# Attention and mixture-of-experts layer: weight load, zero stores, moments and final gathers placed anew

## What was changed

The list of items changes in five ways. The loads and sums of the moments of each chunk (`LA`), the reciprocal roots on GpSimd (`LP`, for chunk 0, chunks 1 to 3 and chunks 4 to 7) and the normalization (`LB`) become separate items. The zeros are stored by ScalarE's DMA queue at the start, and so are the transposed chunks as soon as ScalarE has copied them. The load of the next chunk's `xnT` and of unit 1's stacks comes after chunk 3's transposes. The load of the second layer's weights stands at tile 58 instead of with the last scatter item (tile 43). The final stage has two items: `XG`, from tile 292 on in steps of 12 (the load of `z_d` and the gathers), and `XC`, nine tiles later (sums and store); the last chunk's load of x and its sums come after the last tile. Items of the unit before (`BD`, `RV`, output projection) move by three to four tiles, and each block load (`FX`) comes two tiles earlier.

```diff
@@ -33,7 +33,8 @@
 NW = 4
 LV = 3
 FFN_AT, FFN_STEP = 3 * NK + 6, 11
-XC_AT, XC_STEP = 12 * NK + 6, 12
+XC_AT, XC_STEP = 12 * NK + 4, 12
+BS = 4
 POOL_SET = 1
 WQ = [384, 512]
 
@@ -74,42 +75,44 @@
         its.extend([y for n in names for y in (("M", n), ("D", n))])
 
     def burst_start(q):
+        n = BS * q
         if held:
             its.append(("D", held.pop()))
-        its.append(("FR", q))
-        its.extend([("M", f"h{n}") for n in range(4 * q, min(4 * q + 3, NBLK))])
+        if n % 4 == 0:
+            its.append(("FR", n // 4))
+        its.extend([("M", f"h{i}") for i in range(n, min(n + min(BS, 3), NBLK))])
 
     def burst(q):
-        n = 4 * q
+        n = BS * q
         order = [("D", "h", 0), ("M", "y", 0), ("D", "h", 1), ("M", "h", 3), ("D", "h", 2), ("M", "y", 1), ("D", "y", 0), ("D", "h", 3),
                  ("M", "y", 2), ("D", "y", 1), ("M", "fT", 1), ("M", "y", 3), ("D", "fT", 1), ("D", "y", 2), ("D", "y", 3)]
         for what, head, i in order:
             if head == "fT":
-                if q + 1 < NQ:
-                    its.append((what, f"fT{q + 1}"))
-            elif n + i < NBLK:
+                if (n + BS) % 4 == 0 and (n + BS) // 4 < NQ:
+                    its.append((what, f"fT{(n + BS) // 4}"))
+            elif i < BS and n + i < NBLK:
                 its.append((what, f"{head}{n + i}"))
                 if what == "D" and head == "y" and n + i + NW < NBLK:
                     its.append(("FL", n + i + NW))
 
-    its.extend([("L", 0), ("M", "xT0"), ("D", "xT0"), ("GT", 0)])
+    its.extend([("LA", 0), ("LP", 0, 1), ("LB", 0), ("M", "xT0"), ("D", "xT0"), ("GT", 0)])
     both("k0", "ks0")
-    its.append(("SK", 0))
-    its.append(("L", 1))
+    its.extend([("SK", 0), ("LA", 1), ("LA", 2), ("LA", 3)])
+    its.extend([("M", "v0"), ("D", "v0")])
     both("q0", "qs0")
-    its.append(("SQ", 0))
-    its.append(("L", 2))
-    both("v0")
+    its.extend([("SQ", 0), ("LP", 1, 4)])
+    its.extend([("LA", 4), ("LA", 5), ("LA", 6), ("LA", 7), ("LP", 4, 8)])
     both("qr0", "qr1", "qr2", "qr3")
     its.extend([("SB", 0), ("LS", 0), ("LS", 1), ("LS", 2), ("VZ", 0), ("VZ", 1)])
     for c in range(1, B):
-        its.extend(([("L", c)] if c > 2 else []) + [("M", f"xT{c}"), ("D", f"xT{c}"), ("GT", c)])
-    its.extend([("LS", 3), ("LS", 4), ("LS", 5), ("LX", 1), ("Z",)])
+        its.extend([("LB", c), ("M", f"xT{c}"), ("D", f"xT{c}"), ("GT", c)])
+        if c == 3:
+            its.extend([("LX", 1), ("LS", 3), ("LS", 4), ("LS", 5)])
     route = {1: 0, 3: 1, 5: 2, 7: 3, 9: 4, 11: 5}
     bursts = {}
-    for q in range(NQ):
+    for q in range((NBLK + BS - 1) // BS):
         p = FFN_AT + FFN_STEP * q
-        bursts[p + (p % NK == 10)] = q
+        bursts[p + (p % NK == 14)] = q
     last = NK * U
     late = []
     for p in range(last + LT + LV + 1):
@@ -151,11 +154,11 @@
             if b < B:
                 side.extend(projections(b))
                 due.extend([(p + 8, ("SK", b)), (p + 18, ("SQ", b)), (p + 20, ("SB", b))])
-        if k == 9 and u:
+        if k == 12 and u:
             its.append(("BD", u - 1))
-        if k == 10 and u:
+        if k == 14 and u:
             its.extend([("RV", u - 1), ("M", f"rs{u - 1}"), ("D", f"rs{u - 1}")])
-        if k == 12 and u and u % 2 == 0:
+        if k == 16 and u and u % 2 == 0:
             side.extend([f"o{u // 2 - 1}"])
         if p in route:
             if route[p] == 3:
@@ -163,18 +166,21 @@
             its.append(("RT", route[p]))
         if 12 <= p < 44:
             its.append(("SC", p - 12))
+        if p == 58:
+            its.append(("W2",))
         if p == 60:
             its.extend([("FX", 0)] + [("FL", i) for i in range(NW)])
             both("fT0")
             its.append(("FX", 1))
-        if p - 6 in bursts and bursts[p - 6] + 2 < NQ:
-            its.append(("FX", bursts[p - 6] + 2))
+        if p - 4 in bursts and BS * bursts[p - 4] % 4 == 4 - BS and (BS * bursts[p - 4]) // 4 + 2 < NQ:
+            its.append(("FX", (BS * bursts[p - 4]) // 4 + 2))
         if p >= XC_AT and (p - XC_AT) % XC_STEP == 0 and (p - XC_AT) // XC_STEP < B:
-            b = (p - XC_AT) // XC_STEP
-            its.extend(([("XB", b)] if b == B - 1 else []) + [("XC", b)])
+            its.append(("XG", (p - XC_AT) // XC_STEP))
+        if p - 9 >= XC_AT and (p - 9 - XC_AT) % XC_STEP == 0 and (p - 9 - XC_AT) // XC_STEP < B - 1:
+            its.append(("XC", (p - 9 - XC_AT) // XC_STEP))
         if p not in bursts:
             step()
-    its.extend([("RS", U - 1), ("BD", U - 1), ("RV", U - 1)])
+    its.extend([("XB", B - 1), ("XC", B - 1), ("RS", U - 1), ("BD", U - 1), ("RV", U - 1)])
     both(f"rs{U - 1}", f"o{B - 1}")
     return its
 
@@ -216,10 +222,10 @@
         id_s = sb("id_s", [128, 128])
         ones_s = sb("ones_s", [128, 128])
         iota_s = sb("iota_s", [128, E + 32 + 72 + 1])
-        half_s, eps_s = sb("half_s", [128, NI]), sb("eps_s", [128, NI])
-
-        st_s, mv_s = sb("st_s", [128, NI, 6]), sb("mv_s", [128, NI, 2])
-        ve_s, rstd_s = sb("ve_s", [128, NI]), sb("rstd_s", [128, NI])
+        half_s, eps_s = sb("half_s", [128, NT]), sb("eps_s", [128, NT])
+
+        st_s, mv_s = sb("st_s", [128, NI, 6]), sb("mv_s", [128, NT, 2])
+        ve_s, rstd_s = sb("ve_s", [128, NT]), sb("rstd_s", [128, NT])
         xnT = sb("xnT", [128, L])
         rot_a, rot_b = (sb(n, [128, L]) for n in ("rot_a", "rot_b"))
         rot = sb("rot", [128, L])
@@ -358,9 +364,9 @@
                 sp.dma_start((dst if dst is lower_s else dst[:, :]), src).then_inc(consts, 16)
             for c in range(1, B):
                 sp.dma_start(x_s[c], x_v[c]).then_inc(x_in[c], 16)
-                if c in (1, 2):
+                if c in (3, 7):
                     for a in range(A):
-                        sp.dma_start(bias_rows(c - 1, a), window[C * a:C * a + C]).then_inc(scratch_init[c - 1], 16)
+                        sp.dma_start(bias_rows(c // 7, a), window[C * a:C * a + C]).then_inc(scratch_init[c // 7], 16)
 
             def store_parts(b, i):
                 sp.wait_ge(parts_ready[i], b + 1)
@@ -415,21 +421,13 @@
                     sp.wait_ge(m_filled[n % NM], n // NM + 1)
                     sp.wait_ge(vT_ready, b)
                     sp.dma_start(xnT[:, :], xnT_d[b]).then_inc(xnT_in, 16)
-                elif x_[0] == "SC" and x_[1] == NT - 1:
+                elif x_[0] == "W2":
                     sp.wait_ge(scattered, 16 * 2 * NT)
                     sp.wait_ge(m_filled[turns[f"xT{B - 1}"] % NM], turns[f"xT{B - 1}"] // NM + 1)
                     sp.dma_start(w2_s[:, :], w2).then_inc(w2_in, 16)
-                elif x_[0] == "Z":
-                    sp.wait_ge(zero_ready, 1)
-                    for i in range(NZ):
-                        sp.dma_start(xg_d.rearrange("(p r) d -> p (r d)", p=128)[:, 1024 * i:1024 * i + 1024],
-                                     band[:, :, :].rearrange("p r g -> p (r g)")).then_inc(zeroed, 16)
                 elif x_[0] == "D":
                     head, n = split(x_[1])
-                    if head == "xT" and n > 0:
-                        sp.wait_ge(gT_ready, n + 1)
-                        sp.dma_start(xnT_d[n], stage[n]).then_inc(xnT_out[n], 16)
-                    elif head == "o":
+                    if head == "o":
                         sp.wait_ge(z_ready, n + 1)
                         if n < B - 1:
                             sp.dma_start(z_d[n].rearrange("p (t d) -> p t d", t=NI), xb[:, :, :]).then_inc(z_out, 16)
@@ -479,13 +477,15 @@
                     b = x_[1]
                     after(sp, z_out, 16 * b)
                     sp.dma_start(xb[:, :, :], x_v[b]).then_inc(xb_in, 16)
-                elif x_[0] == "XC" and x_[1] < B - 1:
+                elif x_[0] == "XG" and x_[1] < B - 1:
                     b = x_[1]
                     if b < 3:
                         sp.wait_ge(y_out, 16 * NQ)
                     after(sp, out_done, 16 * (b - 2))
                     sp.wait_ge(z_out, 16 * (b + 1))
                     sp.dma_start(zb[b % 3], z_d[b].rearrange("p (t d) -> p t d", t=NI)).then_inc(zb_in[b % 3], 16)
+                elif x_[0] == "XC" and x_[1] < B - 1:
+                    b = x_[1]
                     sp.wait_ge(zchain, 8 * (b + 1))
                     sp.dma_start(out_v[b], zb[b % 3]).then_inc(out_done, 16)
             sp.wait_ge(out_done, 16 * B)
@@ -495,7 +495,11 @@
             nc.gpsimd.memset(eps_s[:, :], EPS_LN)
             nc.gpsimd.memset(half_s[:, :], -0.5)
             nc.gpsimd.memset(ones_s[:, :], 1.0).then_inc(pool_set, 1)
-            pool.wait_ge(pool_set, 1)
+            nc.gpsimd.memset(band[:, :, :], 0.0).then_inc(zero_ready, 1)
+            nc.gpsimd.memset(P[0][:, 0:C], 0.0)
+            nc.gpsimd.memset(P[0][:, WQ[0]:WQ[0] + C], 0.0).then_inc(pool_set, 1)
+            pool.wait_ge(pool_set, 2)
+            pool.wait_ge(zero_ready, 1)
 
             def rotate(b, i):
```

(43 more changed lines are left out.)

## What the kernel has to compute

```python
xn = layernorm(x)                                  # over 128 features
q, k, v = rotary(xn @ w_q.T) / sqrt(8), rotary(xn @ w_k.T), xn @ w_v.T     # 16 heads of 8
rel = rel_emb[clip(key - query, -32, 32) + 32]
scores = q @ k.T + einsum('bhqd,qkd->bhqk', q, rel)
attn = softmax(where(causal, scores, -1e18))
ctx = attn @ v + einsum('bhqk,qkd->bhqd', attn, rel)
att_out = ctx @ w_o.T
P = softmax(xn @ Wg)                               # 8 experts, the best 2 kept and renormalized
h_e = gelu(xn @ W1[e] + b1[e]);  y_e = h_e @ W2[e] + b2[e]                 # 128 -> 512 -> 128
x = x + att_out + sum_e P_norm[e] * y_e
```

## The kernel as it stood

| | before |
|---|---|
| median of 3 runs | 948.71 us (940.54 to 950.84) |
| profiled execution | 946.61 us, span 944.8 us |
| mean granted TensorE clock | 0.823 |
| busy share of the span: TensorE, VectorE, ScalarE, GpSimd | 67%, 55%, 47%, 35% |
| TensorE busy, 240 to 740 us (five windows of 100 us) | 78.09 to 83.02 us each |
| TensorE busy, 162 to 206 us | 6.53 us |

### Its profile

The page is one execution under the profiler, slowest core; times in us unless marked ns, Lnnn a source line. Parts: engine busy times, 40 slices in busy tenths (PEclk is TensorE's granted clock), DMA queues, the critical chain, the costliest instruction groups (busy, mean ns, idle before and its releaser), DMA issues. The chain is left out here.

```text
span 944.8 us, 25582 instructions
## 1 busy us (share of the span) xinstructions
PE 633.5 (67%) x10380; PEld 447.6 (47%) x10380; DVE 522.6 (55%) x1199; ACT 445.1 (47%) x1410; POOL 327.2 (35%) x321
## 2 busy tenths in 40 slices
PE   4474477115888797887858778788887574546454
PEld 2352344002666476665746547566574353234232
DVE  2355877014765665554555565565558746666773
ACT  0221255012667476665556646666575434333340
POOL 2721477734221442124221243213503354343420
PEclk9756697657899899798998999999997786666676
DMA  8479157157497676584677667785667546756422
GB/s 243 134 178 279 54 153 177 47 143 184 112 213 155 175 189 181 149 186 104 153 192 146 164 146 172 198 186 133 172 156 150 125 120 160 157 118 157 111 66 45
DMA packets 206532, 143.61 MB, mean 152 GB/s; under 512 B 142992, under 2 KB 181008, under 8 KB 204112
## 3 DMA queue, kind: packets, MB, share of 16 engines
q1 hardware_dynamic: 196640, 110.17, 49.0%
q0 software_dynamic: 9776, 31.81, 12.0%
HBM read 90.82 MB, written 53.28 MB: 153 GB/s over the span
## 5 line engine op out<-in xcount | busy, mean ns | idle before, releaser
L631 ACT ACTIVATE P<-S,nmax 128x160 f32<-128x160 f32 (+15 forms) x512 | 246.2, 486 | 352.4 <-DVE nmax L761 189.4
L954 PE MATMUL S<-kst,qst 72*32 72x32 bf16 (+15 forms) x2048 | 150.5, 316 | 162.2 <-ACT P L631 158.6
L782 DVE STREAM_TRANSPOSE PT<-P 128x320 f32<-128x320 f32 (+11 forms) x384 | 207.7, 541 | 50.0 <-ACT P L631 47.6
L962 PE MATMUL S<-bias_s,id_s 128*32 128x64 f32 (+1 forms) x3072 | 192.5, 328 | 2.4 <-issue 2.3
L954 PEld LDWEIGHTS S<-kst,qst 72*32 72x32 bf16 x2048 | 56.4, 102 | 268.4 <-ACT P L631 214.2
L761 DVE TENSOR_REDUCE nmax<-S 128x1 f32<-128x288 f32 (+7 forms) x256 | 140.5, 549 | 60.0 <-PE S L962 57.6
L555 POOL DMA_INDIRECT ffn<-in_w1x,widx x71 | 67.6, 952 | 256.4 <-DVE ffn L839 248.8
L962 PEld LDWEIGHTS S<-bias_s,id_s 128*32 128x32 f32 x3072 | 105.8, 123 | 17.8 <-issue 7.6
L610 ACT ACTIVATE ffn<-M,ffn 128x128 f32<-128x128 f32 x284 | 80.9, 368 | 44.1 <-PE M L935 39.7
L631 ACT ACTIVATION_READ_ACCUMULATOR P<-S,nmax 128x1 f32 x512 | 100.5, 196 | 0.0
L935 PE MATMUL M<-w_s,ffn 128*128 x568 | 76.9, 284 | 24.0 <-ACTq L613 23.9
(11 more groups left out here) (122 smaller groups left out, 635.4 us busy)
## 6 DMA issues: line engine op xcount, KB each, us to landing
bias_s<-bias_d SPq DMA_DIRECT2D x64, 264.0 KB, 6.2
near_d<-P SPq DMA_DIRECT2D x128, 128.0 KB
qst<-part_q SPq DMA_DIRECT2D x48, 192.0 KB
kst<-part_k SPq DMA_DIRECT2D x48, 192.0 KB
bias_d<-qr_s SPq DMA_DIRECT2D x16, 528.0 KB
band<-near_d SPq DMA_DIRECT2D x64, 128.0 KB
xg_d<-band SPq DMA_DIRECT2D x9, 512.0 KB, 14.2
ffn<-xg_d SPq DMA_DIRECT2D x18, 256.0 KB, 6.4
```

Of the source, the lines that this page charges most:

```text
L631: ins = nc.scalar.activation(P[Q % 2][:, base:base + n], S[s % NS][:, 256 * o:256 * o + n], ACT.Exp, bias=nmax[:, s % NS, g:g + 1], accum_ ...
L782: nc.vector.transpose(dst, src).then_inc(t_done, 1)
L954: mm(m[C * a:C * a + C, 256 * o:256 * o + n], qst[i][0:KS, 2 * a + g, C * j:C * j + C], kst[i][0:KS, 2 * a + g, 0:n], start=(o == 0), stop ...
L962: last = mm(dst, id_s[:, C * a:C * a + C], near, start=False, stop=True, skip_group_check=True)
```

## Measured

Faster: a run takes 8.6% less time than it did.

The changed kernel took 864.39 us (median of 4 runs, 861.41 to 867.86) against 946.13 us (median of 4) before: a ratio of 0.9139 with a 95% interval of 0.9074 to 0.9205, or 82 us less.

The account below looks back on a forecast made before the run. Bound taken: one in-order chain of 384 score tiles, where engine waits outlasting three score buffers add to the end. Gains of 13 + 17 + 30 + 2 = 62 us give 887, with an allowance for moving waits 889 us, range 866 to 914.

Parts of the forecast that it names:

- The stretch in the middle hardly changes: Between 230 and 740 us, with TensorE 80% busy: hardly any change, no gain expected.
- The final stage gives about 30 us: VectorE's waits before the sums (z_d 25.9, gathers 9.6, xb 2.7 us): loads nine tiles ahead remove most of the first two.
- The cost at the end: Last chunk's load and sums after the last tile: some 6 us, with about as much freed where they stood before.
- The weights' load at tile 58 gives 17 us: At the scatters: six to eight tiles pass during them and the first block load follows the weights at once; about 17 us.
- SyncE stop next at tile 58 and TensorE at tile 60: During the 64 scatters: the engines' next stops, letting six to eight tiles pass meanwhile.
- The earlier load of `xnT` gives 13 us: Second chunk's key projection, waiting 13.4 us for xnT: earlier load and zeros at the start give about 13 us back.
- The prologue gains 2 us net: At the start: moments taken together gain, ScalarE's zeros (4.84 us at SyncE's pace) and shared DMA engines cost; net 2 us gain.
- worst case: Early zeros cost 12 us, scatter wait keeps its length, last sums add 6 us, middle gains nothing: about 963 us.

## Looking back

### Why the prediction was off: the unit-end moves were left out, the final stage and the start mis-sized

The measured gain was 82 us, from 946.13 to 864.39 us. It has three large causes, each shown by putting one part back into the changed kernel. The final stage (loads of `z_d` and gathers nine tiles ahead of the sums, the last chunk behind the last tile) is worth 39.6 us. The items at the end of a unit (transposed band, relative values, output projection), moved three to four tiles later, are worth 24.4 us. The load of the second layer's weights, moved from tile 43 to tile 58, is worth 22.0 us. The earlier load of `xnT` gave 11.2 us as read from the trace; it was not put back alone, and neither were the moments taken together and the block loads two tiles earlier. The zeros issued by ScalarE at the start cost 10.9 us in the prologue. With them back on SyncE the kernel took 858.31 us, but there the intervals overlap. The parts sum to more than the whole: each was measured with the others in place, and the four executions of one kernel lie 3 to 6.5 us apart.

**"The stretch in the middle hardly changes": this step failed, and it is the main miss.** The forecast gave nothing to the moved unit-end items, since TensorE was 80% busy there. In the trace they saved 14.5 us between the first and the last expert block (448.7 to 434.2 us), and with them alone moved in the kernel before, the whole took 924.52 us instead of 944.25 us. The rows were there to be read. These are TensorE's groups in that stretch, busy time, mean and then idle time before them, first of the kernel before (8 units) and then of the changed one (9):

```profile
L985 PE MATMUL CX<-bandT,relv_s 128*32 128x256 f32 x64 | 7.6, 562 | 19.5 <-DVE bandT L800 19.5
```

```profile
L994 PE MATMUL CX<-bandT,relv_s 128*32 128x256 f32 x72 | 5.8, 391 | 3.2 <-DVE bandT L807 3.1
```

VectorE took the transpose of the band at tile 9, and TensorE wanted it at tile 10. TensorE comes to an item first, so it stood until VectorE had worked off its maxima and transposes of the tiles before. One such place in the kernel before:

```profile
323.08 0.46 DVE L761 TENSOR_REDUCE nmax<-S 128x1 f32<-128x288 f32 x1
323.46 0.70 DVE L782 STREAM_TRANSPOSE PT<-P 128x512 f32<-128x512 f32 x1
...
324.08 1.20 DVE L800 STREAM_TRANSPOSE bandT<-band 128x1024 f32<-128x1024 f32 x1
...
325.34 1.08 PE L985 MATMUL CX<-bandT,relv_s 128*32 128x256 f32 x8 [3.26 <-DVE bandT L800]
```

With the two items at tiles 12 and 14 it stood 3.2 us instead of 19.5 over the stretch. Over the whole span the wait fell from 43.6 to 12.0 us. Whether the later place or the wider gap (two tiles instead of one) does it was not tried apart, nor was the shift of the expert burst that makes room for them. A high busy share did not mean that these waits were covered: the idle time was in one in-order queue, at a place that every unit passes.

The clock follows the same waits. TensorE's granted clock over that stretch was 0.93 of 2.4 GHz before and 0.96 after, and its busy time for the same work fell from 365.2 to 356.0 us. The relative products, which come right behind the wait, had a median of 634 ns before and 403 ns after, over the whole span. The eight products at 325.34 us above took 634 ns each; from 325 to 328 us the granted clock was 0.50, the lower level of 1.2 GHz, and TensorE had stood 3.26 us just before. The same products of the changed kernel at 306.8 us took 403 and 379 ns, with a granted clock of 1.00 from 307 to 310 us. The Trainium skill, "TensorE: Matmul & The Clock Gate", Part 1, names the same two levels, and the trace agrees.

**"The final stage gives about 30 us": the right mechanism, the term too small.** VectorE waited 38.2 us in all before the sums, and the forecast took off a part for what would remain. Nothing of the waits for `z_d` and gathers remained (0 of 35.5 us). With the stage put back in the changed kernel they were 41.8 us, and 44.4 us with the wait for the last chunk's x, and that kernel took 39.6 us more. Why they are longer there than in the kernel before stays open; that the tiles pass faster while the transfers take as long would fit. The cost at the end was estimated at 6 us; from the start of the last exponential to the end it took 21.9 us before and 23.9 us after, so it was 2 us. So it is the term of the loads ahead that was 10 us too small. The end of the changed kernel, by its waits and its timeline of SyncE:

```profile
DVE xb L879 <- DMA xb<-in_x: 7.6, 1, 7.6
```

```profile
839.03 2.55 SPq L475 DMA_DIRECT2D band<-near_d  x4
841.62 0.81 SPq L479 DMA_DIRECT2D xb<-in_x  x1
```

The load of the last chunk is issued right behind the band's and travels beside it. Most of its wait is one that VectorE would have had for the band anyway: in the kernel before it stood 6.1 us there for the band.

**"The weights' load at tile 58 gives 17 us": the size held, the next stop was another one.** From the first scatter to the first copy of block rows it took 17.3 us less. With the load back at tile 43 the kernel took 886.39 us, 22.0 us more, of which 17.2 us lie in this stretch; no row accounts for the other 5 us. The reason was right too: the scatters take GpSimd 88 us in all kernels, and SyncE's stop at the weights' load held up the band stores, so that ScalarE stood 44.9 us at tile 52. With the load later, more tiles pass in the same time. But the forecast had SyncE stop next at tile 58 and TensorE at tile 60, and VectorE stopped before them, at tile 57:

```profile
194.49 0.96 POOL L548 DMA_INDIRECT xg_d<-w_s,slot_i  x1 [0.30 <-issue]
195.46 1.91 POOL L540 TENSOR_TENSOR vz<-v_s,head_s 128x1024 f32<-128x1024 f32 x1
...
197.48 0.71 DVE L831 STREAM_TRANSPOSE v_s<-vT_s 128x512 f32<-128x512 f32 x1 [27.23 <-POOL vz L540]
```

VectorE may overwrite the values `v_s` only when GpSimd has spread them into `vz`, and GpSimd does that behind its last scatter. So five tiles passed instead of six to eight, and a still later load of the weights alone could not pass this stop.

**"The earlier load of `xnT` gives 13 us": it held, for half of the reason given.** From the first tile to the first scatter it took 11.2 us less. The forecast named two causes, the earlier load and the zeros out of SyncE's queue. With the zeros back in that queue, but behind the load of `xnT`, the stretch was the same (33.35 us against 33.34). There the load stood 7.2 us ahead of the zeros; in the kernel before they followed it at once. So the earlier load is enough, and taking the zeros out of the queue adds nothing there.

**"The prologue gains 2 us net": this step failed in sign.** The first score tile came 8.0 us later. ScalarE's nine issues were priced at the 4.84 us that SyncE had needed for them, and they took 11.49 us: the quickest 0.34 us, the longest 1.90 us, while SyncE issued bias windows and chunks of x beside them. The transposes of the first chunk, done on TensorE by about 13.2 us, waited in PSUM for the engine that was issuing. SyncE's own issues beside them stretched too: four window stores took 5.84 us instead of 2.52. With the zeros back on SyncE, ScalarE copied at 14.58 us and the first score tile started at 62.35 us, 10.9 us earlier and 2.9 us ahead of the kernel before. So the rest of the prologue's change gave 2.9 us, and the issues on ScalarE took 10.9 us. The Trainium skill, "DMA: Bandwidth & Descriptors", section "Issuing engines are not separate DMA queues", says that transfers started by several engines run on the same 16 DMA engines, and that the time an engine needs to start one is usually small beside the transfer. The first half agrees with this trace, where the DMA engines were full and both engines' issues stretched. On the second the measurement decides: an issue took 1.54 us in the median, against 8.7 us to landing, and nine in a row held ScalarE 11.49 us. The Trainium skill, "Perfetto Trace Analysis", section "DMA Instruction — HWDGE (DVE, Sync)", says that the DMA engines may begin before all descriptors are made when more are made than the descriptor buffer holds; issues that lengthen as data pile up fit that, but no row here shows the buffer. A busy DMA engine alone isn't the reason: the DMA share was 1.02 from 12 to 24 us in the changed kernel and 1.06 from 71 to 76 us in the kernel before, where SyncE issued the same stores in 0.44 us each. There the bill came with the next issues, the band stores, of which one took 6.08 us though ScalarE issued nothing; in the changed kernel, without the zeros ahead of them, the longest of these four took 0.51 us. And with the nine stores back on SyncE, where they took up to 2.99 us each with a DMA share of 1.03, ScalarE's own stores of 256 KB among them took 0.33 or 0.34 us. So full DMA engines alone don't make an issue long, and a second issuing engine is neither needed for it nor enough; data already waiting in the issuer's own queue fits these rows, but it was not tried apart.

In sum, terms of 13, 17, 30 and 2 us stood against 11.2, 17.3, about 40 and -8.0 us in the traces; the errors of the last two nearly cancel, and the 24.4 us of the unit-end items had no term at all. With these items put back the kernel took 888.82 us, almost the forecast 889 us, and that is luck: one term was 10 us too small and another 10 us too large. The forecast's worst case, 12 and 6 us on top of 948.71 us, adds up to 967 us and not to the stated 963.

### What to carry to other kernels

In a chain of engines that walk one list in order, price every item that a change moves, small ones included: look for the line whose idle time ends on the item just ahead of it in another engine's queue, sum it over all its repetitions, and don't let a busy share of 80% stand for "covered". Here it paid to put the consumer two items behind its producer instead of one, both later in the unit, and to start loads nine tiles before their use. A blocked issuing queue holds all that stands behind it, and when one stop is moved away, look for the engine that stops next (here GpSimd's, 27.2 us). The price of a DMA issue taken from one place of a trace doesn't hold at another; keep a burst of them off an engine that the next step needs.

### What was not expected of the hardware

Issuing one and the same 512 KB store took 0.44 us in the median at one place and 1.54 us at another, with the DMA engines full at both. For ScalarE that was time in which it did nothing else: its first copy came at 24.91 us instead of 14.52. The other surprise is how far short, repeated waits reach: the products right behind them ran at a median of 634 ns instead of 403 ns, beside a granted clock of 0.93 instead of 0.96 over the middle stretch.
